# Three low parts of the experts' down weights move from VectorE to GpSimd

### Which function is being tuned?

```python
x = x + xattn(layernorm(x), ctx, Wq, Wkv, Wc)             # x: 8 x 112 x 256
xf = layernorm(x).reshape(-1, 256)                        # 896 tokens
topw, topi = top_k(softmax(xf @ gate_w.T), 2)
topw = topw / topw.sum(-1)
hg = einsum('th,ehi->eti', xf, wg)                        # wg, wu: 8 x 256 x 352
hu = einsum('th,ehi->eti', xf, wu)
eo = einsum('eti,eih->eth', silu(hg) * hu, wd)            # wd: 8 x 352 x 256
y = einsum('te,eth->th', wdense(topw, topi), eo)
shared = silu(xf @ swg) * (xf @ swu) @ swd
x = x + y + shared
```

### What does the change do?

GpSimd gets a `low_down` of its own and makes the low parts of experts 0, 1 and 2 after its last token split, before it waits for the row numbers; VectorE loses these three. The semaphore counts of all eight are unchanged, and TensorE waits for eight as before. The definition of `gather` moves up unchanged, and the first three gathers are written out. ScalarE makes the high part of expert 3 one step earlier, and TensorE transposes the heads of sequence 0 between the two halves of `attend(1)`, not after them.

```diff
+            def low_down(e):
+                pool.wait_ge(wd_hi_ready, e + 1)
+                nc.gpsimd.tensor_tensor(wd_lo[:, e, :, :], wd_sb[:, e, :, :], wd_hi[:, e, :, :], ALU.subtract).then_inc(wd_split, 1)
...
             split_tokens(6)
             split_tokens(7)
...
+            low_down(0)
+            low_down(1)
+            low_down(2)
+            pool.wait_ge(rows_ready, 1)
+            pool.wait_ge(xn2_stored, 16 * B)
+            gather(0)
+            gather(1)
+            gather(2)
...
-            pool.wait_ge(rows_ready, 1)
-            pool.wait_ge(xn2_stored, 16 * B)
-            for i in range(RING):
-                gather(i)
...
             attend(1, 0)
+            heads_transpose(0)
             attend(1, 1)
-            heads_transpose(0)
...
             shared_silu(6)
+            high_down(3)
             shared_silu(7)
-            high_down(3)
             shared_silu(8)
...
             low_up(2)
-            low_down(0)
             low_up(3)
             low_gate(0)
             add_shared(1)
             add_shared(2)
-            low_down(1)
             low_gate(1)
             low_up(4)
             add_shared(3)
             low_gate(2)
-            low_down(2)
             low_gate(3)
```

More of the change, by code:

```diff
@@ L516, in _, with gather @@
             deviations(2)
+            def low_down(e):
+                pool.wait_ge(wd_hi_ready, e + 1)
+                nc.gpsimd.tensor_tensor(wd_lo[:, e, :, :], wd_sb[:, e, :, :], wd_hi[:, e, :, :], ALU.subtract).then_inc(wd_split, 1)
+            def gather(i):
+                if i >= XRING:
+                    pool.wait_ge(xgT_ps, i - XRING + 1)
+                pool.indirect_dma_start(out=xg[i % XRING], out_offset=None, in_=xn_dram[:, :],
+                                        in_offset=bass.IndirectOffsetOnAxis(ap=get_at[:, i:i + 1], axis=0)
+                                        ).then_inc(got[i % XRING], 16)
             gather_best(0)
```

### What does the profiler show before the change?

The page is one execution under the profiler, slowest core; times in us unless marked ns, Lnnn a source line. Parts: engine busy times, 40 slices in busy tenths (PEclk is TensorE's granted clock), DMA queues, the critical chain, the costliest instruction groups (busy, mean ns, idle before and its releaser), DMA issues.

```text
span 243.8 us, 4505 instructions
## 1 busy us (share of the span) xinstructions
PE 220.4 (90%) x1485; PEld 180.1 (74%) x1486; DVE 161.4 (66%) x358; ACT 112.3 (46%) x206; POOL 91.7 (38%) x124
## 2 busy tenths in 40 slices
PE   7899999999999999999899998999999999998000
PEld 7675756774775778999696666999999999998000
DVE  5655887898799392559738999565555546554563
ACT  2552657565665778346419901333433333344020
POOL 5232013896535306540064000156555655333130
PEclk9999999999999999999999999999999999999655
DMA  6924668759293600000023000021222222100375
GB/s 188 256 70 148 173 229 271 225 199 300 83 332 113 198 0 19 23 19 0 3 65 87 0 0 3 0 82 62 72 73 71 74 59 73 46 0 0 95 210 151
DMA packets 20227, 24.81 MB, mean 102 GB/s; under 512 B 2671, under 2 KB 18319, under 8 KB 20208
## 3 DMA queue, kind: packets, MB, share of 16 engines
q1 hardware_dynamic: 17024, 18.32, 24.3%
q0 software_dynamic: 2400, 5.51, 7.5%
q10 hardware_dynamic: 784, 0.72, 1.1%
HBM read 20.87 MB, written 4.59 MB: 104 GB/s over the span
## 4 chain that ended last, share of the span: by engine, by line
PE 74%; DVE 15%; DMA 5%; issue 2%; SPq 1%; ACT 1%; DVEq 0%; POOLq 0%; ACTq 0%
PE ps L581 17%; PE ps L777 16%; PE ps L800 9%; PE ps L717 8%; PE ps L651 6%; PE ps L626 4%; PE ps L667 3%; PE ps L687 3%; PE ps L611 3%; DVE wg_lo L1580 3%; DVE wd_lo L1572 2%; DVE wu_lo L1576 2%; DMA wg_sb<-expert_rows 2%; DMA x_all<-in_x 2%; PE ps L640 2%
## 5 line engine op out<-in xcount | busy, mean ns | idle before, releaser
L554 POOL DMA_INDIRECT expert_rows<-y_sb,put_at x21 | 21.1, 1005 | 57.1 <-DVE y_sb L1564 57.1
L745 PE MATMUL ps<-swd_sb,ctx_sb 128*112 128x256 f32 (+1 forms) x96 | 23.7, 392 | 1.3 <-DVE attn_both L1527 1.0
L1548 DVE TENSOR_TENSOR hid<-ps,g_silu 128x352 f32<-128x352 f32 x21 | 11.0, 525 | 18.5 <-PE ps L777 18.5
L745 PEld LDWEIGHTS ps<-swd_sb,ctx_sb 128*112 128x112 f32 (+1 forms) x96 | 15.7, 176 | 8.8 <-issue 4.1
L1446 DVE TENSOR_REDUCE logit_max<-ps 112x8 f32<-112x896 f32 x16 | 17.4, 1088 | 5.1 <-PE ps L651 5.1
L1109 ACT ACTIVATE hidT_hi<-ps 128x384 fp32r<-128x384 f32 x21 | 10.3, 493 | 21.9 <-PE ps L581 21.9
L1109 ACT ACTIVATE attn_both<-ps 112x896 f32<-112x896 f32 (+2 forms) x22 | 16.7, 780 | 7.9 <-PE ps L581 7.9
L547 POOL DMA_INDIRECT xg<-normed_tokens,get_at x12 | 11.7, 977 | 19.9 <-DVE get_at L1543 16.1
L1214 ACT ACTIVATE g_silu<-ps 128x352 f32<-128x352 f32 x21 | 9.8, 464 | 19.8 <-PE ps L777 19.8
L1447 DVE TENSOR_TENSOR attn_both<-ps,logit_max 112x896 f32<-112x896 f32 x16 | 17.5, 1092 | 0.5
L1557 DVE TENSOR_TENSOR hidT_lo<-ps,hidT_hi 128x384 fp32r<-128x384 f32 x21 | 11.7, 558 | 8.2 <-ACT hidT_hi L1109 8.2
(11 more groups left out here) (186 smaller groups left out, 554.6 us busy)
## 6 DMA issues: line engine op xcount, KB each, us to landing
wg_sb<-in_L_ffn_wg SPq DMA_DIRECT2D x8, 352.0 KB, 3.9
wu_sb<-in_L_ffn_wu SPq DMA_DIRECT2D x8, 352.0 KB, 4.5
ctx_sb<-in_ctx SPq DMA_DIRECT2D x8, 256.0 KB
wd_sb<-in_L_ffn_wd SPq DMA_DIRECT2D x8, 256.0 KB, 4.5
ctx_sb<-in_ctx SPq DMA_DIRECT2D x8, 119.0 KB
normed_tokens<-xn SPq DMA_DIRECT2D x8, 112.0 KB, 2.5
wg_sb<-expert_rows SPq DMA_DIRECT2D x8, 112.0 KB, 3.7
out<-xn SPq DMA_DIRECT2D x8, 112.0 KB, 2.0
```

The costliest lines, as they stand in the source:

```text
L554: pool.indirect_dma_start(out=y_dram[:, :], out_offset=bass.IndirectOffsetOnAxis(ap=put_at[:, i:i + 1], axis=0), in_=y_sb[i % RING][:, :], ...
L745: last = mm(bank(DOWN_BANK[b % len(DOWN_BANK)], L, D), shT[at, c, b * L:(b + 1) * L], swd_sb[at, c, :], start=c == 0, stop=c == SC - 1, ti ...
```

### How fast was the old version?

| what | value |
|---|---|
| median of 3 runs | 243.57 us |
| lowest and highest | 243.52 and 244.35 us |
| profiled execution's own time | 245.57 us |
| its span in the profile | 243.8 us |
| TensorE busy over the span | 220.4 us (90%) |
| VectorE busy | 161.4 us (66%) |
| ScalarE busy | 112.3 us (46%) |
| GpSimd busy | 91.7 us (38%) |
| chain that ended last | TensorE 74%, VectorE 15%, DMA 5% |

### What was expected?

VectorE's chain to the first expert tile, with TensorE hardly less busy, then TensorE in the expert tiles, were taken as bounds. TensorE's 0.37 + 0.37 = 0.74 us off 243.57 us gave 242.8 us, range 242.2 to 243.6 us.

### What happened to the run time?

Slower: a run takes 2.5% more time than it did.

The changed kernel takes 249.56 us (median of four, 248.36 to 251.81) against 243.57 us for the kernel before in the same comparison (243.52 to 244.35 us; a fourth run of it, 247.43 us, fell in a slower state and is left out). The ratio is 1.0246, with a 95% interval from 1.015 to 1.0343: it is slower by about 6.0 us.

The account below looks back on a forecast made before the run.

Parts of the forecast that it names:

- The subtractions on GpSimd: Before the gathers: three subtractions of 1.74 us, 5.2 us in all, fit GpSimd's 16.1 us wait for row numbers; gathers no later.
- The strongest way to a slower kernel: Subtractions slow VectorE's short operations leading to the row numbers: a third of 5.2 us, 1.7 us; 244.5 us; slower chance 0.06.
- VectorE's long stretch: VectorE's gapless work, 128 to 152 us: loses 2.6 us of low parts, of which TensorE can give back 0.74 us.
- The two stops of TensorE: TensorE waits for VectorE before the last shared product and the first up matrix's low product: 0.37 us each, both saved.
- The third stop: Before the first tile's transposes: 0.47 us for the multiplication between TensorE's own results, which stays.
- The exchanged orders of the heads transpose and of one high part: Both move work inside stretches where neither TensorE nor ScalarE is held by them; counted as nothing.

### Why was the prediction wrong?

The main cause of the measured 6.0 us is that GpSimd's three subtractions block short VectorE instructions that stand on the way to TensorE. Three of the five VectorE instructions with two operands from SBUF that ran in that time waited for the end of a 1.82 us subtraction: a minimum over 8 columns took 1.80 us instead of 0.17 us, and the choice of the experts ended 3.9 us later. With the subtractions replaced by fills with zero, which read nothing from SBUF, the same instructions took their old times; with GpSimd held back until they were done, the blocking moved to the next such instructions, of which two took 3.07 us instead of 0.36 us.

This is what the Trainium skill says on the page "SBUF — State Buffer", section "Who interferes with whom": a VectorE instruction with two SBUF inputs contends with a GpSimd instruction that reads SBUF, not with one that only writes, and, in its section "Summary: rules for kernel authors", the second of the two to issue waits until the first has finished. The trace agrees, with 1.80 us for 8 columns beside a 1.82 us subtraction; with GpSimd held back, a sum over one operand kept its 0.22 us beside the same subtractions.

Point by point:

- *The subtractions on GpSimd cost 1.74 us each and fit into its 16.1 us of idle time, so that the gathers start no later.* This step failed: it put the cost of the subtractions on the other engines at nothing, and that cost was 3.72 us up to TensorE's rank count and 2.78 us behind it. The size of a subtraction was nearly right (1.82 us), and there was room. But idle time of GpSimd was counted as free without a look at what VectorE runs in it. In that time VectorE makes the very row numbers that GpSimd waits for, so the subtractions lengthened the wait that they were to fill: the first gather starts at 130.24 us, before at 122.85 us (0.9 us of it is the later start of this profiled execution).
- *The strongest way to a slower kernel: the subtractions slow VectorE's short operations, a third more on 5.2 us, 244.5 us.* This named the right engines and the right chain, with a far too small chance (0.06 for slower by over 0.5%) and size. An even share of 5.2 us was the wrong measure for it: the operations are not slowed, three of them are stopped, and the waits are set by the length of GpSimd's instruction, not by VectorE's. 3.9 us followed where 1.7 us had been put down, and at the rank count, not at the wait for the row codes that it pointed to (0.96 us before, 0.70 us after). When the subtractions were cut into pieces of 0.74 us, no blocked operation took more than 0.6 us longer than before.
- *TensorE's clock had no term, neither in the sum nor in the slower way.* In the kernel before, the rank count started 0.23 us after the choice of the experts ended, in the changed kernel 0.09 us after it. So TensorE had about 0.15 us of slack there, and it stood still for 3.5 us; then its granted clock was 0.50, the lower of the two levels, from 117 to 122 us, and the way from the rank count to the shared down products took 2.78 us more. With 32 transposes that nobody reads put into the stop the clock stayed at 1.00, that way took 7.05 us, and the kernel 246.03 us.
- *VectorE's long stretch gives TensorE back 0.74 us.* The mechanism was right and the size too small: 1.06 us, in the changed kernel and, without GpSimd, with the three low parts moved into VectorE's own 3.83 us gap ahead of the first low part of the up weights (242.66 us against 243.86 us). The two stops of TensorE, 0.37 us each, are counted from the modelled end of the product before; the timeline from the first shared down product of the gapless group to the first gate product gained 0.43 us, and from there to the transposes 0.62 us. The third stop, 0.47 us ahead of those transposes, stayed, as the prediction said.
- *The exchanged orders of the heads transpose and of one high part are worth nothing.* Right: alone they took 244.07 us against 243.86 us.

In sum: +3.72 us until the rank count, +2.78 us behind it at the lower clock, -1.06 us later, which is +5.44 us of the measured 6.0 us; where the other 0.5 us lies is open.

### What carries over to other kernels?

Before work goes to GpSimd because it is idle, list what VectorE runs at that time and which of it has two operands in SBUF, and ask whether that leads to what the critical engine waits for; then price it by the length of GpSimd's instruction, at most once for each such VectorE instruction (here three of five were blocked). Look first for a gap of the engine that already does the work: VectorE was idle for 3.83 us, waiting for the first high part of the up weights, and there the same three subtractions cost nothing and the 1 us was won. If TensorE loses its work for some us, add the time that the products behind the stop take at the lower clock (here 2.8 us behind a stop of 3.5 us).

### What did the runs show that I had not expected?

- Of two VectorE instructions in a row with two operands from SBUF, each can wait for a GpSimd instruction (the two products `slot_k`, with GpSimd held back: 1.26 and 1.89 us), or the second can slip through behind the first (the minimum and the maximum `g_atf`, in the changed kernel: 1.80 and 0.16 us). Both patterns came up beside the same three subtractions.
- Fills on GpSimd, which left instructions with two operands alone, made a cast and two operations with a constant on integers, 16 columns wide, 0.46 to 0.60 us longer each; the last two overlap, so the chain grew by 0.98 us. The same page of the Trainium skill ("SBUF — State Buffer", section "Who interferes with whom") says that copies, casts and operations with a scalar can enter a mode that takes the shared ports, and then contend with GpSimd; these three rows agree with it.
- TensorE's stop of 3.52 us was followed by a stretch at a granted clock of 0.50, and so were one of 3.69 us (GpSimd held back) and one of 2.62 us (subtractions cut into pieces); behind the stop of 1.93 us (fills) the clock of the profiled execution stayed at 1.00.
- 32 transposes whose results nobody reads kept the granted clock at 1.00 through the same 3.5 us.
